# Four zero products at TensorE's head in place of nine, and none in front of the first folding

## What was changed

Two numbers: the head issues four zero products, and the three in front of `fold_qk` are not issued. The two in front of `rows0` of graph 0 and the five in front of `turn_K3` of graph 2 stay.

```diff
 FILLERS = """
-    0:fold_qk=3 0:rows0=2 2:turn_K3=5"""
+    0:rows0=2 2:turn_K3=5"""
...
-HEAD_FILLERS = 9
+HEAD_FILLERS = 4
```

## The program it belongs to

```python
# layer 0, 8 heads, 256 nodes of 128 features a graph
feat_proj = (feats @ fc_w + fc_b).reshape(bs, n, HEADS, dim).transpose(0, 2, 1, 3)
q = feat_proj @ q_w + q_b
k = feat_proj @ k_w + k_b
logits = q + jnp.swapaxes(k, -1, -2)
masked = leaky_relu(logits + (1.0 - adj_mat[:, None]) * NEG, negative_slope=0.01)
out = softmax(masked, axis=-1) @ feat_proj          # per head
out = sigmoid(out.transpose(0, 2, 1, 3).reshape(bs, n, HEADS * dim) @ fp_w + fp_b + feats)
x = layernorm(x + out)
# then a GIN layer, a GIN layer with RMS norm and SiLU, and a 4-head attention layer
```

## Baseline

| what | value |
|---|---|
| time, median of 3 runs | 136.02 us (135.93 to 136.14) |
| the profiled execution's own time | 135.84 us |
| its span on the slowest core (core 3) | 134.1 us |
| spans of cores 0 to 7 | 133.8, 131.5, 132.0, 134.1, 131.7, 131.9, 131.8, 131.6 us |
| mean granted TensorE clock of cores 0 to 7 | 0.967, 0.971, 0.972, 0.957, 0.972, 0.972, 0.971, 0.971 |
| TensorE busy (share of the span) | 122.3 us (91%) |
| VectorE busy | 114.7 us (86%) |
| ScalarE busy | 92.0 us (69%) |
| GpSimd busy | 53.4 us (40%) |
| share of TensorE in the chain that ended last | 79% |

### One profiled run, no edit

How to read it: one execution, slowest core, us unless ns; L and a number is a source line. 1 busy time by engine, 2 the same in 40 slices (tenths; PEclk the granted TensorE clock), 3 DMA queues, 4 the chain that set the end, 5 groups by cost and what they waited for, 6 DMA issues and landing times.

```text
span 134.1 us, 2700 instructions; the slowest of 8 cores (131.5 to 134.1 us)
## 1 busy us (share of the span) xinstructions
PE 122.3 (91%) x787; PEld 91.5 (68%) x787; DVE 114.7 (86%) x387; ACT 92.0 (69%) x223; POOL 53.4 (40%) x95
## 2 busy tenths in 40 slices
PE   6999999999999999999999999999998897888710
PEld 2389564679579975999898978777686754645210
DVE  6736279997999999999999989589789997999991
ACT  4002279999999889969832596765699678999300
POOL 2000408406003892095076276914341634182341
PEclk9995599999999999999999999999999999999985
DMA  4699971000000000000000000000000000001012
GB/s 128 178 287 232 329 234 45 5 0 0 2 0 5 0 0 0 7 0 2 0 5 0 0 0 0 10 0 0 0 0 0 0 5 0 0 0 39 7 39 78
DMA packets 4574, 5.49 MB, mean 41 GB/s; under 512 B 336, under 2 KB 3920, under 8 KB 4560
## 3 DMA queue, kind: packets, MB, share of 16 engines
q1 hardware_dynamic: 4560, 5.32, 13.8%
HBM read 4.79 MB, written 0.52 MB: 40 GB/s over the span
## 4 chain that ended last, share of the span: by engine, by line
PE 79%; DVE 8%; ACT 7%; issue 3%; POOLq 1%; DVEq 0%; POOL 0%; ACTq 0%
PE bank L538 22%; PE bank L525 11%; PE bank L550 6%; PE bank L577 5%; DVE Wt L960 3%; ACT Wt L725 3%; PE bank L486 3%; PE bank L650 3%; PE bank L508 3%; PE bank L622 3%; PE bank L568 3%; PE bank L594 3%; PE bank L456 3%; PE bank L559 3%; PE bank L475 2%
## 5 line engine op out<-in xcount | busy, mean ns | idle before, releaser
L725 ACT ACTIVATE Wt<-bank,minus_E,E 128x256 f32<-128x256 f32 x96 | 46.1, 578 | 0.4 <-PE bank L508 0.2
L960 DVE SCALAR_TENSOR_TENSOR Wt<-Wt,E,limit 128x256 f32<-128x256 f32 x96 | 44.3, 524 | 0.1
L538 PE MATMUL bank<-G,Wt 128*128 128x129 f32 x256 | 31.8, 276 | 0.0
L538 PEld LDWEIGHTS bank<-G,Wt 128*128 128x128 f32 x256 | 30.3, 191 | 1.6 <-issue 1.1
L525 PE MATMUL bank<-Wp,xT 128*128 128x512 f32 x32 | 16.8, 624 | 0.0
L982 DVE SCALAR_TENSOR_TENSOR zsum<-bank,rden,zsum 128x128 f32<-128x128 f32 x56 | 15.5, 343 | 0.3
L1159 POOL TENSOR_TENSOR row_R<-row_R 40x256 f32<-40x256 f32 (+1 forms) x6 | 4.7, 787 | 18.6 <-ACT row_R L697 18.6
L681 ACT COPY G<-bank 128x512 f32<-128x512 f32 x16 | 9.4, 602 | 2.1 <-PE bank L525 2.0
L508 PE MATMUL bank<-row_R,select 72*128 72x256 bf16 x48 | 9.1, 277 | 0.7 <-POOL row_R L1162 0.6
L622 PE MATMUL bank<-Wt,V 128*64 128x256 f32 x64 | 9.2, 390 | 0.2 <-DVE Wt L960 0.2
L1127 POOL TENSOR_TENSOR x_twice<-zsum,x_twice 128x256 f32<-128x256 f32 x3 | 3.1, 1030 | 14.6 <-ACT zsum L742 14.6
(11 more groups left out here) (143 smaller groups left out, 239.7 us busy)
## 6 DMA issues: line engine op xcount, KB each, us to landing
adjT<-adjT SPq DMA_DIRECT2D x4, 256.0 KB, 10.0
late_sb<-late SPq DMA_DIRECT2D x1, 833.0 KB, 12.2
rows_sb<-row_pack SPq DMA_DIRECT2D x1, 704.0 KB, 10.4
xT<-xT SPq DMA_DIRECT2D x4, 128.0 KB, 6.9
fpw_sb<-fpw SPq DMA_DIRECT2D x1, 512.0 KB, 7.1
x_in<-x SPq DMA_DIRECT2D x4, 128.0 KB, 11.3
out<-x SPq DMA_DIRECT2D x4, 128.0 KB, 1.8
fold_sb<-fold SPq DMA_DIRECT2D x1, 320.0 KB, 3.4
```

What stands on the lines that cost most here:

```text
L538: mm = pe.matmul(out_bank[:, k:k + GV], Wt[p][:, m, h, n * P:(n + 1) * P], G[p][:, m, h, :], start=m == 0, stop=m == NB - 1)
L725: nc.scalar.activation(weight_buffer[s][p][:, m, h, :], bank(g, f"spread{s}", c)[:, k * N:(k + 1) * N], ACT.Relu, scale=E[s][p][:, m, h:h ...
L960: nc.vector.scalar_tensor_tensor(out=w, in0=w, scalar=E2[s][p][:, m, h:h + 1], in1=limit[g][:, m, :], op0=ALU.add, op1=ALU.min).then_inc(s ...
```

## Measured

Change in run time: +0.36%.

| | before | with the change |
|---|---|---|
| time, median of 16 runs each | 136.02 us (135.76 to 136.14) | 136.39 us (136.09 to 136.90) |
| ratio | | 1.0036, 95% interval 1.0027 to 1.0045 |
| the profiled execution: own time, slowest span | 135.84 us, 134.1 us (core 3) | 136.54 us, 134.8 us (core 0) |
| spans of cores 0 to 7 | 133.8, 131.5, 132.0, 134.1, 131.7, 131.9, 131.8, 131.6 us | 134.8, 134.6, 131.7, 133.8, 132.1, 133.9, 132.1, 131.5 us |

The kernel became 0.36% slower.

What follows compares the result with a forecast made beforehand. TensorE was taken as the limit where the change acts, held back by zero products. Terms -2.85 + 2.1 + 0.3 + 0.4 gave about 0; with the slowest core put at +0.3 us, 136.3 us, range 134.8 to 137.6.

Steps and rivals of the forecast that it cites:

- Gain at the start of folding: Start of folding: with four head products TensorE is free at about 3.0 us, waits for weights until 3.65, gaining 2.85 us.
- Cost of folding at the half level: Folding: 16 pieces plus four small ones, run at the half level throughout, cost about 2.1 us more.
- two zero products: Just before the rows: the two remaining zero products take 0.3 us more.
- The rows product: First rows product, behind the folding: takes 0.4 us more.
- The sum: Start through rows product: -2.85 + 2.1 + 0.3 + 0.4 = about 0; slowest core then put at +0.3 us.
- Cores with less delay: Cores waiting less for their weights gain less at the start of folding and lose about 0.5 us.
- The way to the other side: Close products from about 8 to 12 us restore late cores' full level one stretch earlier: 134.6 us; over 0.2% faster: 0.33.
- The reading of the clock: Head zero products run at the half level, 1.2 GHz, despite the clock column: 0.45 us each against 0.30 later.

## Review

### Why the prediction was right, and which of its terms were off

**Outcome.** Forecast: 136.3 us, range 134.8 to 137.6, slower the likeliest. Measured: 136.39 us against 136.02, ratio 1.0036 (1.0027 to 1.0045). The direction and the size came out, in part by luck: the forecast added its terms up to about 0 for the slowest core and then put that core at +0.3 us, a step for which it gave no term.

**The main cause.** The work up to the rows now runs at the half level, and on the core that ends last this costs 0.4 us more than the earlier start gives back. In the kernel before, twelve zero products hold TensorE until 5.4 to 6.4 us and folding, the multiplying of weights by weights, then runs at the full level (16 pieces in 1.95 us). With the change folding starts when its weights land, between 3.40 and 4.42 us, and runs at the half level (3.57 us). From the slowest core before to the slowest with the change folding starts 2.14 us earlier, while folding, the rows product and the first half of the value folding cost 2.54 us more. The slowest core of a run went from a median of 134.2 to 134.6 us.

How late the latest core is then depends on the landing of one transfer and on when the full level comes back. These are the cores of four profiled executions on which folding and both halves of the value folding run at the half level:

| cores at the half level through folding and value folding | folding starts | rows start | span |
|---|---|---|---|
| with the change, core 3 | 3.40 us | 8.19 us | 133.8 us |
| with the change, core 5 | 3.54 us | 8.32 us | 133.9 us |
| with the change, core 1 | 4.10 us | 9.00 us | 134.6 us |
| with the change, core 0 | 4.27 us | 9.06 us | 134.8 us |
| no products in front of the rows, five cores | 3.64 to 4.08 us | 8.05 to 8.62 us | 133.5 to 134.5 us |
| the same, core 5 | 3.80 us | 8.21 us | 136.3 us |
| three products put back, seven cores | 4.57 us | 9.37 us | 134.3 to 135.0 us |
| weights delayed, core 2 | 4.78 us | 10.51 us | 135.4 us |
| weights delayed, core 5 | 5.92 us | 10.71 us | 135.7 us |
| weights delayed, core 4 | 5.78 us | 11.91 us | 137.3 us |

From the first line to the last the rows start 3.72 us later and the span is 3.5 us longer. Core 5 of the kernel without products in front of the rows falls out: it got the full level back only behind its second pair of value products, after 20 us, where core 0 with the change has it before 18 us. Requesting another transfer ahead of the weights ("weights delayed" in the table), so that TensorE could start on them 1.4 us later on average (5.3 in place of 3.9 us), made the kernel 1.47 us slower (137.86 against 136.39). But the same exchange cost 1.17 us in the kernel before (137.19 against 136.02), so it does not show that the end has become more exposed to the landing. Nor was the start of folding fixed before: it varied from 5.39 to 6.41 us over the cores, as widely as the landing does now. What the traces show is that folding now starts on the transfer on all eight cores, where before none waited for it.

**Gain at the start of folding, forecast 2.85 us.** Too large for the core that ends last. I took the landing from the slowest core of before (3.65 us). It was the earliest of the eight: in the same execution VectorE reads these weights at 3.61 us there and at 4.01 to 4.63 us on the others. Of the four late cores now, the two that end last are those with a late landing: core 0 begins at 4.27, 2.14 us before the 6.41 of before. The core that does get the early landing, core 3, gained 1.0 us at the rows (8.19 against 9.19) but had 0.24 us left at the second pair of value products (17.25 against 17.49), because the full level did not come back earlier for it, and 0.3 us at the end (133.8 against 134.1).

**Cost of folding at the half level, forecast 2.1 us and 0.3 us for two zero products.** Measured together, from the start of folding to the start of the rows: 4.79 us against 2.78, or +2.01 (about 1.8 for folding with its small products, 0.2 for the two zero products). The step held; it was 0.4 us too high.

**The rows product, forecast 0.4 us.** Measured 1.06 against 0.68 us, +0.38.

**The sum, forecast about 0 and +0.3 us for the slowest core.** On the two slowest cores: -2.14 + 2.01 + 0.38 = +0.25. The first half of the value folding adds 0.15 to 0.2 (1.91 against 1.72 us, a part of which had still been at the full level); at the next small products, behind that first half, the core is 0.40 us behind (11.75 against 11.35), at the second pair of value products 0.46 (17.95 against 17.49). From there the delay passes through unchanged: 0.47 us at the attention products near 40 us, 0.50 near 75 us, 0.52 us at 127.5 us, near TensorE's end. VectorE's last normalisation starts 0.54 us later (131.68 against 131.14). The spans differ by 0.7, so the rest arises behind it, where only the last store is left. Over all runs the slowest core moved by 0.4. Two errors, a gain taken 0.7 us too large and a cost taken 0.4 us too high, offset each other in part; the first half of the value folding was no term of the sum.

**Cores with less delay lose about 0.5 us.** The median of cores that are not late went from 131.6 to 131.9 us, +0.3.

**The way to the other side, 134.6 us.** It said that closely packed products from 8 to 12 us bring the full level back one stretch earlier on late cores. With the change alone this did not happen: 54% of the cores are late, 45% before. The level can come back earlier, though. With four more zero products in front of the rows every core in the trace had the level back by about 14 us, no span exceeded 134.3 us, and the kernel took 135.77 us, ratio to before 0.9980 (0.9958 to 1.0002), although the rows began later. Taking the two in front of the rows away gave 136.51 us with 68% late cores.

**The reading of the clock.** The prediction took the head to be at the half level against the clock column, because one zero product took 0.45 us there and 0.30 us later. That held: with the change the column says 1.00 on all cores while zero products take 0.5 us and folding 3.57 us or more. The Trainium skill, TensorE: Matmul & The Clock Gate, Part 1, says that "the default state is throttled, and activity releases the throttle"; the traces agree, with a folding of 3.57 us after idle time with the change and of 1.95 us after twelve products before. The same part, under Seeing it yourself, warns that recorded clock events on this chip have been observed to be unreliable; the column at 1.00 with the change agrees.

**What stays open.** How many zero products would be best was not sought. Why one core wins the full level while its neighbour with the same timeline does not is not shown. The two late cores of before (133.8 and 134.1 us) are the two whose last three zero products ran slowest, in 1.11 and 1.49 us against 0.81 to 0.95, so the level rose latest there; one execution is too little to call this the rule. In the kernel before with the weights delayed, the time rose by 1.17 us although the twelve products were kept; the trace is of a quick run only, and the cause was not settled.

### What to carry to other kernels

Filler products at a head do two things that must be priced apart: they can raise the engine's level (after twelve all eight cores folded at the full one, after nine six of eight, after seven one of eight), and they hide a load that lands before they end, here at 5.4 to 6.4 us. Take them away and what ends last may be another core, the one whose load lands late; so price the gain with the latest landing among all cores, not with that of the core that is slowest today. Fillers between the folding and the first rows products can be worth more than their own time: six in place of two took the kernel from 136.39 to 135.77 us. And a full level that is won early and soon lost can be worth less than none: with the three products put back one such core had it back only after 21 us and ended at 136.3 us, against 134.3 to 135.0 for its seven neighbours. With nine products at the head two such cores had it back by 16.7 us and ended at 133.0 and 133.3 us. So ask when the level comes back, and not only when it is first won.

### What the runs showed of the hardware

The clock column can read 1.00 through half-speed work: on core 0 with the change it does so from the first product to 15.8 us at least. In the core that fell it agreed with the durations from the fall on (0.50 from 8.5 us) and was wrong ahead of folding, where it read 1.00 and zero products took 0.43 us or more. Its mean over the slowest core even went up, from 0.957 before to 0.982 with the change, although folding took 3.57 instead of 1.95 us.

With the three products put back, one core kept the half level from 8.3 to about 21.5 us, 13 us, with TensorE busy in 4.97 of the 5.5 us from 8.5 to 14 us and in all of the time from 14 to 17. Another, in the kernel with nine products at the head, kept the full one through the value folding, where it is lost on five of its neighbours, and with 130.1 us had the shortest span of the traces.
